# A decoder's loads, first convolution and second attention in a new order, with the second attention's scores made a second time in turned form

### What does this kernel compute?

```python
def _L0_attn_ref(x, w_qkv, w_o):                     # 16 heads of 128
    probs = jax.nn.softmax(scores, axis=-1)
    values = jnp.einsum('bhqk,bhkd->bhqd', probs, v)
    return jnp.einsum('bsf,fh->bsh', values, w_o)    # values laid out as (b, s, heads * 128)

def _L0_xattn_ref(k, v, q, ssm_kernel, D, head_dim): # k = v = context, q = x
    kv = einsum('bhil,bhjl->bijhl', k_, v_)          # causal convolution over l, by FFT
    out = y + kv * D[None, None, None, :, None]      # y = kv convolved with ssm_kernel
    out = jnp.einsum('bijhl,bhil->bjhl', out, q_)

def _L1_attn_ref(x, wq, wk, wv, wo):                 # 32 query heads and 8 key/value heads of 8, rotary
    scores = jnp.einsum('bhtd,bhsd->bhts', q, k) / math.sqrt(HD)
    scores = scores + mask[None, None, :, :]         # causal
    attn = jax.nn.softmax(scores, axis=-1)
    y = jnp.einsum('bhts,bhsd->bhtd', attn, v)
    y = y.transpose(0, 2, 1, 3).reshape(B, T, D)
    return y @ wo.T

x = _layernorm(x + _L0_attn_ref(x, L0_attn_w_qkv, L0_attn_w_o), axis=-1)
x = _layernorm(x + _L0_xattn_ref(ctx_2048, ctx_2048, x, L0_xattn_ssm_kernel, L0_xattn_D, 8), axis=-1)
x = _layernorm(x + _L0_ffn_ref(x, ...), axis=-1)
x = _layernorm(x + _L1_attn_ref(x, L1_attn_wq, L1_attn_wk, L1_attn_wv, L1_attn_wo), axis=-1)
x = _layernorm(x + _L1_xattn_ref(x, L1_xattn_k, fside_S2_0, ctx_2048, ctx_2048, 8), axis=-1)
x = _layernorm(x + _L1_ffn_ref(x, ...), axis=-1)
```

### What was edited?

The output weights' second and third quarters are loaded ahead of the first Toeplitz matrices, these come in two halves, and TensorE takes the third quarter of the projection and the key weights before the first part of the convolution; the third part now runs whole behind the turning. In the second attention the scores are made as before, but only for the row maxima. They are made once more in turned form (keys x queries, with the queries spread by ScalarE instead of the keys), with the causal mask turned as well; the four maxima of a quartet are turned by one transpose, spread to the query heads by one multiplication, and subtracted by a matmul with a stationary of -1 on top of the turned scores. ScalarE's exponential reads these banks and writes the turned probabilities. The quartets of matmuls of 32 rows are mixed so that three of one kind and one of another stand together. Lines on semaphores are cut.

```diff
--- before.py
+++ after.py
@@ -54,10 +54,11 @@
 
 NQ, NKV, HD = 32, 8, 8
 REP = NQ // NKV
-S1_BANKS = (3, 4, 5, 2, 7, 6, 3, 4)
-YSUM_BANKS, Y_BANKS = (5, 3), (2, 4)
-V_BANK = 6
-O1_BANK = 7
+S1_BANKS = (3, 4, 5, 2, 4, 5, 2, 6)
+T1_BANKS = (7, 0, 1, 3, 4, 5, 2, 7)
+YSUM_BANKS, Y_BANKS = (0, 3), (1, 6)
+V_BANK, M1_BANK = 6, 6
+O1_BANK = 4
 VPAD = 3 * HD
 V1, O1 = 8 * P, 8 * P + NKV * HD
 Q_COLS = O1 + D
@@ -184,7 +185,10 @@
         s1 = sb("s1", [P, 1])
         r1 = sb("r1", [P, 1])
 
-        SC, PT, ke = yc, (kv, space(0, 4)), space(5, 2)
+        PT, ke, qe, me = (kv, space(0, 4)), space(5, 2), yc[:, 0:2, :], yc[:, 2:4, :]
+        own_head = sb("own_head", [P, REP])
+        largest1 = spread.rearrange("p n c -> p (n c)")[:, 2048 - 2 * P:2048].rearrange("p (r c) -> p r c", r=2)
+        minus = work[:, 4 * 512 + 384:5 * 512]
         causalb = sb("causalb", [P, S], BF16)
         t_cos, t_sin = space(7, 2, 2 * S), space(8, 2, 2 * S)
         qk = work[:, 9 * 512:9 * 512 + 4 * S].rearrange("p (r w t) -> p r w t", r=2, w=2)
@@ -220,7 +224,8 @@
         k0_in, v0_in = ([sem(f"{n}{i}") for i in range(2)] for n in ("k0_in", "v0_in"))
         qk_in, v_in = ([None] + [sem(f"{n}_in{g}") for g in range(1, NG)] for n in ("qk", "v"))
         wo0_in = [sem(f"wo0_in{g}") for g in range(NG)]
-        toep0_in, toep1_in, wres_in, wq1_in = (sem(n) for n in ("toep0_in", "toep1_in", "wres_in", "wq1_in"))
+        toep0_in = [sem(f"toep0_in{i}") for i in range(2)]
+        toep1_in, wres_in, wq1_in = (sem(n) for n in ("toep1_in", "wres_in", "wq1_in"))
         moe_in = [sem(f"moe_in{n}") for n in range(NM)]
         down0_in = [sem(f"down0_in{j}") for j in range(2)]
         gu1_in, wd1_in, ad1_in, low1_in, bd1_in = (sem(n) for n in ("gu1_in", "wd1_in", "ad1_in", "low1_in", "bd1_in"))
...
@@ -286,6 +291,10 @@
                 sp.dma_start(ring[:, g * QKV:g * QKV + QK_COLS], w_attn0[g, :, 0:QK_COLS]).then_inc(qk_in[g], 16)
                 sp.dma_start(ring[:, g * QKV + QK_COLS:(g + 1) * QKV], w_attn0[g, :, QK_COLS:QKV]).then_inc(v_in[g], 16)
 
+            def load_toep(half):
+                heads = slice(half * CH // 2, (half + 1) * CH // 2)
+                sp.dma_start(toep[:, heads, :], toep0[:, heads, :]).then_inc(toep0_in[half], 16)
+
             sp.dma_start(ring[:, QKV:QKV + HG * DK * P], w_attn0[1, :, 0:HG * DK * P]).then_inc(q1_in, 16)
             sp.dma_start(ring[:, QKV + HG * DK * P:QKV + QK_COLS], w_attn0[1, :, HG * DK * P:QK_COLS]).then_inc(qk_in[1], 16)
             sp.dma_start(ring[:, QKV + QK_COLS:2 * QKV], w_attn0[1, :, QK_COLS:QKV]).then_inc(v_in[1], 16)
@@ -296,9 +305,11 @@
             for g in range(NG):
                 if g == 1:
                     qk_then_v(3)
-                    sp.dma_start(toep[:], toep0).then_inc(toep0_in, 16)
+                if g == 3:
+                    load_toep(0)
                 heads = slice(g * HG, (g + 1) * HG)
                 sp.dma_start(wo0[:, heads, :], w_out0[:, heads, :]).then_inc(wo0_in[g], 16)
+            load_toep(1)
             sp.dma_start(wres[:], w_res).then_inc(wres_in, 16)
             for n in range(NM):
 
@@ -341,7 +352,7 @@
 
         def turn_banks(n):
 
-            return ((0, 4), (7, 6), (7, 6), (6, 7), (7, 4))[n]
+            return ((0, 4), (7, 6), (1, 6), (6, 7), (7, 4))[n]
 
         def rows_of(t, n):
 
@@ -409,8 +420,9 @@
                 pool.tensor_tensor(heads_of(n), ident.unsqueeze(1).broadcast_to([P, CB, P]), weights, ALU.mult)\
                     .then_inc(diag_done, 1)
 
-            pool.wait_ge(toep0_in, 16)
             for n in range(NC):
+                if n % (NC // 2) == 0:
+                    pool.wait_ge(toep0_in[2 * n // NC], 16)
                 pool.wait_ge(diag_done, n + 1)
                 near = toep[:, n * CB:(n + 1) * CB, 0:P]
                 pool.tensor_tensor(near, near, heads_of(n), ALU.add).then_inc(skip_in_toep, 1)
@@ -550,24 +562,25 @@
             load_table(ACT.Exp)
 
 
-            def evac_probs(n):
-                act.wait_ge(p_psum, n + 1)
-                act.activation(PT[n // 4][:, n % 4, :], bank[:, n % 2, :], ACT.Copy).then_inc(p_evac, 1)
-
             act.wait_ge(qk_psum, 2)
             act.activation(qk1, bank[:, 1, :], ACT.Copy).then_inc(qk1_done, 1)
+
+            def spread_queries(r):
+                act.wait_ge(rotated[r], 1)
+                for q in range(REP):
+                    ins = act.activation(qe[:, r, q * S:(q + 1) * S], qk[:, r, 0, :], ACT.Copy, scale=cst[:, C_HQ + q:C_HQ + q + 1])
+                ins.then_inc(qe_done, 1)
+
+            spread_queries(0)
             act.wait_ge(v_psum, 1)
             act.wait_ge(vn_ones, 2)
             act.activation(Vn3, bank[:, V_BANK, 0:NKV * HD].rearrange("p (g d) -> p g d", g=NKV), ACT.Copy).then_inc(vn_done, 1)
             act.wait_ge(wd1_in, 16)
             act.activation(wd1_hi, wd1[:], ACT.Copy).then_inc(wd1_rounded, 1)
+            spread_queries(1)
             for n in range(NKV):
-                act.wait_ge(shifted1, n + 1)
-                row = SC[:, n % 4, :]
-                act.activation(row, row, ACT.Exp, scale=HD ** -0.5).then_inc(p_exp, 1)
-                if n >= 1:
-                    evac_probs(n - 1)
-            evac_probs(NKV - 1)
+                act.wait_ge(t_psum, n + 1)
+                act.activation(PT[n // 4][:, n % 4, :], bank[:, T1_BANKS[n], :], ACT.Exp, scale=HD ** -0.5).then_inc(p_exp, 1)
             load_table(ACT.Sqrt)
             deviation(3)
 
@@ -743,6 +756,9 @@
 
 
 
+            dve.memset(largest1, 0.0).then_inc(m_clear, 1)
+            dve.tensor_reduce(own_head[:], ident.rearrange("p (m x) -> p x m", m=4)[:, 0:REP, :], AX, ALU.add).then_inc(own_set, 1)
+            dve.memset(minus, -1.0)
             dve.memset(Vn, 0.0).then_inc(vn_ones, 1)
             dve.memset(one8[:, 0:VPAD], 0.0)
             dve.memset(one8[:, VPAD + HD:], 0.0)
@@ -760,15 +776,24 @@
                 dve.wait_ge(y_psum, r + 1)
                 dve.tensor_tensor(yT[:, r, :], bank[:, Y_BANKS[r], 0:S], yr[:, r, :], ALU.mult).then_inc(yt_done, 1)
 
-            for n in range(NKV):
-
-                dve.wait_ge(sc_psum, n + 1)
-                sc = by_head(bank[:, S1_BANKS[n], :])
-                link(dve.tensor_reduce(mx[:, n % 2, :], sc, AX, ALU.max))
-                if n >= 4:
-                    dve.wait_ge(p_psum, n - 3)
-                dve.tensor_tensor(by_head(SC[:, n % 4, :]), sc, mx[:, n % 2, :].unsqueeze(2).broadcast_to([P, REP, S]),
-                                  ALU.subtract).then_inc(shifted1, 1)
+            def largest_scores(r):
+                dve.wait_ge(m_clear, 1)
+                for m in range(4):
+                    dve.wait_ge(sc_psum, 4 * r + m + 1)
+                    dve.tensor_reduce(largest1[:, r, 32 * m:32 * m + REP], by_head(bank[:, S1_BANKS[4 * r + m], :]), AX, ALU.max)\
+                        .then_inc(max_done, 1)
+
+            def spread_largest(r):
+
+                dve.wait_ge(own_set, 1)
+                dve.wait_ge(mt_psum, r + 1)
+                turned = bank[:, M1_BANK, (r + 1) * S:(r + 2) * S].unsqueeze(1).broadcast_to([P, REP, S])
+                own = own_head[:].unsqueeze(2).broadcast_to([P, REP, S])
+                dve.tensor_tensor(me[:, r, :].rearrange("p (q t) -> p q t", q=REP), turned, own, ALU.mult).then_inc(me_done, 1)
+
+            for r in range(2):
+                largest_scores(r)
+                spread_largest(r)
             normalize_y(0)
             normalize_y(1)
             dve.wait_ge(wo1_done, 1)
@@ -964,14 +989,13 @@
             project(3, (2,))
             scores(3)
             attn_out(1)
+            attn_out(2)
+            key_weights(3)
             conv0(0)
-            key_weights(3)
-            attn_out(2)
             attn_out(3)
             conv0(1)
-            conv0_half(2, 0)
             turn(0)
-            conv0_half(2, 1).then_inc(conv0_done, 1)
+            conv0(2)
             conv0(3)
             begin_with_x(3, 1)
 
@@ -1072,11 +1096,16 @@
                 pe.matmul(by_head(bank[:, S1_BANKS[n], :]), identb[:], causalb[:].unsqueeze(1).broadcast_to([P, REP, S]),
                           start=True, stop=False, skip_group_check=True)
 
+            def mask_turned(n):
+                pe.matmul(by_head(bank[:, T1_BANKS[n], :]), causalb[:], identb[:].unsqueeze(1).broadcast_to([P, REP, S]),
+                          start=True, stop=False, skip_group_check=True)
+
             pe.wait_ge(identb_set, 1)
             pe.wait_ge(causal_set, 1)
             for n in range(4):
                 mask_scores(n)
-            keep_busy(0, 2)
+            mask_turned(0)
+            keep_busy(0, 1)
             turn(2)
 
 
@@ -1091,18 +1120,24 @@
                         ins = pe.matmul(bank[:, r, w * S:(w + 1) * S], wq1[:, k, cols], xT[:, k, :], start=(k == 0),
                                         stop=(k == DK - 1))
                 ins.then_inc(qk_psum, 1)
-            def scores1(r):
```

(83 more changed lines are left out.)

### What does the profiler show before the change?

The page is one execution under the profiler, slowest core; times in us unless marked ns, Lnnn a source line. Parts: engine busy times, 40 slices in busy tenths (PEclk is TensorE's granted clock), DMA queues, the critical chain, the costliest instruction groups (busy, mean ns, idle before and its releaser), DMA issues.

```text
span 153.1 us, 2724 instructions; the slowest of 8 cores (148.4 to 153.1 us)
## 1 busy us (share of the span) xinstructions
PE 137.7 (90%) x1076; PEld 120.7 (79%) x1076; DVE 76.8 (50%) x186; ACT 67.4 (44%) x134; POOL 36.7 (24%) x39
## 2 busy tenths in 40 slices
PE   7789999889499697999999999979998999999990
PEld 7679999789399585999999976834776575999980
DVE  1012424303412685779767744479936765435513
ACT  3013342421523681997274453467971100932710
POOL 0000019920840499190000000097000600000000
PEclk9999999999999999999999999999999999999998
DMA  5799999999999999999999995100000000000000
GB/s 122 166 317 333 315 295 256 336 307 357 373 318 305 287 309 341 359 288 332 334 339 331 342 350 205 68 0 0 4 0 0 4 2 0 4 0 0 0 0 34
DMA packets 6747, 29.61 MB, mean 193 GB/s; under 512 B 720, under 2 KB 2256, under 8 KB 5584
## 3 DMA queue, kind: packets, MB, share of 16 engines
q1 hardware_dynamic: 6464, 29.32, 59.7%
q10 hardware_dynamic: 272, 0.13, 0.3%
HBM read 29.32 MB, written 0.13 MB: 192 GB/s over the span
## 4 chain that ended last, share of the span: by engine, by line
PE 53%; DMA 19%; SPq 13%; DVE 6%; ACT 5%; issue 2%; DVEq 0%
DMA ring<-w_moe 19%; PE bank L1046 6%; PE bank L937 4%; PE bank L1007 4%; PE bank L1011 4%; PE bank L1014 4%; PE bank L1189 4%; PE bank L1240 4%; PE bank L1237 3%; SPq L301 2%; PE bank L1104 2%; SPq L299 2%; SPq L287 2%; PE bank L1246 2%; PE bank L848 2%
## 5 line engine op out<-in xcount | busy, mean ns | idle before, releaser
L864 PE MATMUL bank<-xT,ring 128*128 128x128 f32 x192 | 24.1, 281 | 2.6 <-DMA ring<-w_attn 2.6
L864 PEld LDWEIGHTS bank<-xT,ring 128*128 128x128 f32 x192 | 22.7, 196 | 3.7 <-DMA ring<-w_attn 3.6
L452 ACT ACT_TABLE_LOAD x10 | 12.8, 1283 | 1.4 <-PEq L1366 1.2
L720 DVE SCALAR_TENSOR_TENSOR work<-bank,rw,work 128x96 f32<-128x96 f32 x32 | 7.9, 308 | 5.0 <-issue 2.4
L631 DVE COPY work<-bank 128x512 f32<-128x512 f32 x4 | 2.8, 692 | 14.8 <-PE bank L864 14.8
L937 PE MATMUL bank<-cst 128*128 128x256 f32 x40 | 10.0, 382 | 0.0
L339 POOL TENSOR_TENSOR conv<-cT 128x256 f32<-128x256 f32 x8 | 4.6, 612 | 22.0 <-DMA cT<-ctx_t 22.0
L457 ACT ACTIVATE sd<-mv,eps 128x1 f32<-128x1 f32 x6 | 1.8, 292 | 17.7 <-DVE mv L613 17.7
L503 ACT ACTIVATE rounded<-ring 128x1536 fp32r<-128x1536 f32 x4 | 5.9, 1484 | 8.2 <-DMA ring<-w_moe 8.2
L893 PE MATMUL bank<-wo,work 128*128 128x256 f32 x32 | 7.5, 381 | 2.2 <-DMA wo<-w_out 2.2
L361 POOL TENSOR_TENSOR moe_lo<-ring,rounded 128x768 fp32r<-128x768 f32 (+1 forms) x3 | 7.0, 2356 | 8.2 <-ACT rounded L503 8.2
(11 more groups left out here) (178 smaller groups left out, 324.8 us busy)
## 6 DMA issues: line engine op xcount, KB each, us to landing
ring<-w_moe SPq DMA_DIRECT2D x8, 768.0 KB, 27.5
toep<-toep SPq DMA_DIRECT2D x2, 2048.0 KB, 27.3
down<-w_down SPq DMA_DIRECT2D x2, 1536.0 KB, 30.5
ring<-w_attn SPq DMA_DIRECT2D x5, 512.0 KB, 10.2
ring<-w_attn SPq DMA_DIRECT2D x2, 1024.0 KB, 16.8
wo<-w_out SPq DMA_DIRECT2D x4, 512.0 KB, 24.0
wo<-w_gu SPq DMA_DIRECT2D x1, 1536.0 KB, 33.8
wq<-w_attn SPq DMA_DIRECT2D x1, 1344.0 KB, 34.1
```

The source lines that it names most:

```text
L452: act.activation(spare[:, loads[0]:loads[0] + 1], eps[:], function)
L720: ins = dve.scalar_tensor_tensor(HW[:, c % 2, f], bank[:, (2, 3, 5)[c % 3], f], rw[:, EC * c + e:EC * c + e + 1], SG[:, c % 3, f], ALU.mul ...
L864: ins = pe.matmul(bank[:, w, h * S:(h + 1) * S], wqkv[:, g, w, h, k, :], xT[:, k, :], start=(k == 0), stop=(k == DK - 1))
```

### How long did it take before?

| what | value |
|---|---|
| time, median of 3 | 154.87 us (154.81 to 155.46) |
| the profiled execution, its own time | 154.93 us |
| span of its slowest core (7) | 153.1 us; cores 148.4 to 153.1 us |
| mean granted TensorE clock, cores 0 to 7 | 0.998, 0.989, 0.983, 1.000, 0.987, 0.989, 1.000, 0.997 |
| busy on core 7 | PE 137.7 us (90%), DVE 76.8 (50%), ACT 67.4 (44%), POOL 36.7 (24%) |
| share of the chain that ended last | PE 53%, DMA 19%, SPq 13%, DVE 6%, ACT 5% |
| PE L893 (output projection of the first attention) x32 | 7.5 us busy, 2.2 us idle before, released by DMA wo<-w_out |
| loads of the DMA queue | 29.32 MB, 192 GB/s over the span |

### What was expected?

It took ScalarE's expert-chunk rounding to bound the first norm, and TensorE's arrival at the second sums to bound the second attention. From 154.87 us, +0.9 - 0.6 + 0.6 us for half-speed risk gave 155.8 us, range 153.4 to 158.2.

### Faster or slower?

The edit cost 2.4% of the run time.

The changed kernel takes 158.83 us (157.91 to 160.16) against 155.13 us (154.80 to 156.79) for the kernel before, measured together: a ratio of 1.0236, with a 95% interval of 1.0191 to 1.0282. It is slower by 3.7 us, outside the range of the forecast. The profiled execution took 158.44 us; its slowest core was core 5 with a span of 156.6 us, the others 150.3 to 156.2 us. The granted TensorE clocks of the cores were 0.989, 0.987, 0.978, 0.989, 0.989, 0.966, 0.984 and 0.978.

The account below looks back on a forecast made before the run.

Parts of the forecast that it names:

- first stage: Output weights, convolutions and first layer norm: new loads and order were to cost 0.9 us, plus 0.6 us for half-speed risk.
- The wait for output weights goes, and the first norm does not come sooner: Before the first norm: TensorE's 2.2 us wait disappears, but rows still turn at the same time, 52.81 us, behind ScalarE's rounding.
- TensorE idles about 4 us ahead of the turning: Before the first norm's rows are turned: TensorE, some 3 us ahead in its work, stands idle about 4 us.
- Two heads more behind the turning: Convolutions after the first norm's turn: two whole ones instead of one and a half, adding 0.9 us.
- Half speed behind the idle time: Convolutions after the first norm's turn: longer idling may halve their speed, up to 3 us, chance four in ten; 0.6 us added.
- The second attention gains 0.6 us: Second attention: last exponential near 112.7 us, TensorE at the second sums near 113.3, stage ends near 116.3, gaining 0.6 us.

### Why was the prediction wrong?

The main cause of the measured outcome is a wait that turned into a slower clock. In the changed kernel TensorE is through its work early and stands idle for up to 5 us ahead of the turning of the first norm's rows. Behind it the granted clock was 0.50 on the slow cores, and the first of the convolutions behind the turning ran at half speed. From the first norm to the second the affected cores took 10.3 to 11.7 us. With that idle time fed by six dummy matmuls, and nothing else changed, no core lost the clock there, the cores on which TensorE still idled took 8.75 us, and the longest span (the slowest core's) fell from 155.8 to 154.45 us, against 153.3 for the kernel before. So keeping the clock gave back 1.35 of the 2.5 us that the change cost there; the other 1.15 us fit the two heads moved behind the turning (up to 0.9 us) and the second attention (0.34 us). With the first stage's change alone the kernel was 1.2% slower on a chip where most cores kept the clock; with the second attention alone it was 0.3% slower there, and with the whole change but half a convolution put back ahead of the turning 0.2%, which neither interval can tell from nothing.

**The wait for output weights goes, and the first norm does not come sooner: right, for a reason that was only partly seen.** The 2.2 us of waiting are gone, and the slowest core turned its rows at 53.46 us against 52.81. The prediction put the norm's date down to ScalarE, which rounds the second expert chunk before it takes the deviation. On the core it had read that was the last wait, by 0.39 us. The larger wait is VectorE's: it makes the remainder of the first expert chunk (50.11 to 51.87 us on the changed kernel's slowest core) ahead of the norm's statistics (51.79), and on all eight cores of the changed kernel the statistics began as that subtraction ended, while the second rounding added 0.24 us at most. With both engines' work on these chunks put behind the norm the rows were turned at 45.95 to 50.00 us instead of 48.15 to 51.41, and the idle time was gone.

**TensorE idles about 4 us ahead of the turning: right on the slow cores.** It was 4.81 us on the slowest core, and 1.9 to 5.0 us on seven of eight.

**Two heads more behind the turning cost 0.9 us: right in size where the clock holds.** The cores that kept the clock took 8.75 to 8.9 us from norm to norm, against 7.86 on the undisturbed cores of the kernel before. Against that kernel's slow cores (8.2 to 8.35 us) it is 0.4 to 0.6 us, because their turning came late: on most TensorE was still at work, on the slowest ScalarE was still rounding.

**Half speed behind the idle time, up to 3 us, four chances in ten, so 0.6 us in the likeliest case: this is the step that failed.** The price was right: 10.25 to 11.68 us against the 8.75 us with a full clock is 1.5 to 2.9 us, and 1.7 us on the slowest core. The chance was wrong, and so was its use. The metric is the slowest of eight cores. In the two profiled executions of the changed kernel seven of eight and five of eight cores lost the clock, and the slowest was one of them both times; in all 12 executions compared the slowest core had a mean clock of 0.957 to 0.978. A drop that half of the cores suffer is in practice in every execution's time. The trace of the kernel before already held the evidence: the two cores that had waited 2.63 and 2.82 us for output weights lost the clock behind it, the four that had waited 1.35 to 2.24 us kept it, so an idle time of 4 us was likely to cost it on every core that had one. The prediction took one such core for a risk of four in ten and put in 0.6 us, half of what even four tenths of 3 us would be. And averaging gave a number that is none of the outcomes: near 155.2 us if the clock holds on all cores, 157 to 158 us if one loses it.

**The second attention gains 0.6 us: wrong in sign, by 0.94 us.** It lost 0.34 us, on every core, in the stretch from the third norm to the fourth. The subtractions on VectorE and the copies on ScalarE did go, and the last exponential ends 13.86 us behind the first scores, half a microsecond sooner than the last copy did before (14.39). But from there to the norm it takes 4.16 us instead of 3.29, because TensorE is not ready: from 113.47 to 117.18 us it works at the first set of sums, the last shift alone (1.12 us for one bank of four), the weighing and the residual, and only then begins the second set. The prediction had it there 14.1 us behind the first scores; it was 14.8. Which step of that count was 0.7 us short stays open, since its working was not written down; from 110.75 us on the trace shows no wait of TensorE, so what fills the time is its own work.

**The sum.** From the slowest core of before to the slowest of after, 153.1 to 156.6 us, the stretches give +1.0 us for a later start of the first norm, +2.2 us from the first norm to the second, -0.05 us to the third and +0.34 us to the fourth. The first of these is not shown to come from the change. It follows the first expert chunk, whose rounding began at 48.53 us on the one core and at 47.53 on the other; traced on another chip, the latest first norm of the changed kernel began at 49.73 us and that of the kernel before at 50.82, and it moves by several microseconds from core to core.

### What carries over to other kernels?

Work taken out of an engine's way is worth only what the next wait leaves of it; ask what ends that wait, and what the engine's clock does in the time freed. The same holds for a repair: with the first norm put ahead of the expert chunks the idle time there was gone, but TensorE then waited 2.5 us for a VectorE copy further on, and seven of eight cores lost the clock behind that. A risk that each core runs by itself belongs in the forecast of the slowest core at the chance that any core meets it, and a forecast over two distinct outcomes should name one of them. Where the idle time can't be removed, let the filler wait for the event that makes it needed: six matmuls in two portions tied to the arriving chunk kept the clock, while nine in one piece were paid in full where the wait was missing.

### What did the runs show of the hardware?

Two chips timed the kernel before alike (155.04 and 155.11 us) with different clocks: on one the granted clock was 0.81 over long stretches of the first attention on every core traced (the kernel before had mean clocks of 0.95 to 0.98 on nearly all cores there), on the other 1.0 with drops to 0.5 behind waits. The changed kernel was 2.5% slower on the second; on the first it was not timed whole, but its two halves alone cost 1.2 and 0.3%, so a comparison across chips could have misled.

A 128x256 copy on VectorE that takes 0.29 us alone took 2.87 us beside GpSimd's subtractions and ended 0.15 us behind them. The engine that waited for it then lost its clock as well: on the seven cores where the granted clock fell to 0.50 the copy cost 3.8 to 4.9 us in all, on the one that kept 1.0 it cost 2.5 us.

Four matmuls of 32 rows on four row tiles took TensorE no longer than one: four banks 1.14 us, a single one 1.12 us. So a shift that can't be put beside three others costs as much as all four.
